# A conditional adapter on one Trainium2 core: the Wdd loads regrouped into 4 MB transfers over x_sb and the ring, and two chunks of x loaded apart

## The chip, the cores and the metric

The kernel runs on one core of one Trainium2 chip. The metric is the device time of one execution in microseconds, lower is better. Before the change it is 244.94 us, the median of 3 runs (244.87 to 246.79).

## The reference

For each of 16 batches a low-rank adapter is applied to x (512 positions by 512 features, float32). The two weight matrices of the adapter are themselves made from a condition vector of 128 numbers per batch:

```python
dWd = ((h_lang @ Wdd.T + bdd) * 0.1).reshape(B, 128, 512)
dWu = ((h_lang @ Wdu.T + bdu) * 0.1).reshape(B, 512, 128)
down = relu(einsum('bld,bnd->bln', x, Wd + dWd) + bd)
up = einsum('bln,bdn->bld', down, Wu + dWu) + bu
return x + up
```

Wdd and Wdu have 65,536 rows of 128 numbers, 33.55 MB each. x is 16.78 MB in and 16.78 MB out. These four make up nearly all of the 101.84 MB that the kernel moves.

## The kernel before, in words

Everything is float32. The features are cut into 4 chunks of 128 (c = 0 to 3), the batches into groups of 6, 6 and 4 (g = 0, 1, 2). `x_sb` (128 KB in each partition) holds all of x and, after the additions, all of the output. The work has three stages.

*Down weights.* Wdd is 32 tiles of 1 MB, used as 16 pairs p. `gen_wdd(p)` (lines 153 to 160) waits for the pair, then makes 8 products of it with the condition into `gen_ps`, and counts `generated`. VectorE (`weights`, lines 268 to 282) transposes `gen_ps` (L276), which frees it for the next pair (`gen_free`), then scales, adds the base weights and writes 32 columns of `neck` (L279), and counts `weights_ready`. Four pairs fill the weights of one chunk c for all 16 batches. The pairs come through 4 slots of 2 MB that lie in the upper half of `x_sb` (L86 to L92, L115 to L119): pair p is loaded once pair p - 4 has been multiplied. As the slots are emptied the region is handed over to x.

*Down products.* `down(first, end, c, n)` (lines 172 to 181) multiplies chunks c to c + n - 1 of the given batches by `neck`, adding up in one of 6 banks `main_ps`. It needs the weights of the chunk and the load of x. After the fourth chunk ScalarE's relu overwrites `neck` with the result (L342).

*Up.* Wdu comes as 32 tiles of 1 MB through `ring` (5 slots of 1 MB, L109 to L113; tile t is loaded once tile t - 5 has been multiplied, counted by `wdu_used`). `gen_wdu(m)` (L162 to L170) multiplies tiles 2m and 2m + 1, VectorE writes `wu`. `ups` (L183 to L191) makes the outputs, VectorE adds x and the bias in place (L295, `add_xs`), and `store` (L94 to L99) sends the result out.

The order of each engine's work is written out by hand. SyncE's (SP's) queue carries all loads of Wdd, x and Wdu, and three stores late; ScalarE's (ACT's) queue carries the condition and small biases (`small`, L334), the base weights (`bases[0]`, L335, and `bases[1]` at L339, once pair 14 has been multiplied) and ten stores. SP's order is in `loads_and_stores` (L115 to L145): the 16 pairs with x of group 0 between them, `x(1,0,2)` and Wdu tiles 0 and 1 after pair 12 (`generated` 13), `x(1,2,2)` and tiles 2 and 3 after pair 13, `x(2,0,2)` and tiles 4 and 5 after pair 14, `x(2,2,2)` after pair 15, then the other Wdu tiles, each behind its wait for the ring. Here `x(g,c,n)` is n chunks from c of group g in one transfer. TensorE's order is in `products` (L193 to L259): pairs 0 to 11; then the down products of group 0 with pairs 12 to 15 between them (L199 to L212); group 1 (L214, L217) with `gen_wdu(0)` between; and so on to `ups(3, 0, 16)` (L259).

Of the kernel before, what the change touches and what calls it, by code (L numbers as in the profile page):

```python
# [5 lines left out]
BATCH, SEQ, DIM, NECK, COND = 16, 512, 512, 128, 128  # L6
P = 128
DCH = DIM // P
# [7 lines left out]
BANK = 512  # L16
PER = BANK // QUAD
TILE = NQ * BANK
TILES = NECK * DIM // TILE
PAIRS = TILES // 2  # L20
CH_TILES = TILES // DCH
CH_PAIRS = PAIRS // DCH
RING = 5
SLOTS = 4
MAIN_BANKS = 6
DELTA_SCALE = 0.1


def build(nc, wdd, wdu, bases, small, x, out):
# [4 lines left out]
    with ExitStack() as ctx:  # L34
# [3 lines left out]
        def sem(name):  # L38
            return ctx.enter_context(nc.semaphore(name))


        x_sb = sbuf("x_sb", [P, BATCH * DCH * SEQ])
# [4 lines left out]
        ring = sbuf("ring", [P, RING, TILE])  # L47
# [3 lines left out]
        cond_t = small_sb[:, 0:QUAD]  # L51
        bd_col = small_sb[:, QUAD:QUAD + 1]
        BU = QUAD + 1
        raw = wu[:, 1].rearrange("p b n -> p (b n)").rearrange("p (k n) -> p k n", k=4)
# [4 lines left out]
        bases_loaded = sem("bases_loaded")  # L59
        up_bases_loaded = sem("up_bases_loaded")  # L60
        small_loaded = sem("small_loaded")
        wdd_loaded = [sem(f"wdd_loaded{n}") for n in range(SLOTS)]
        wdu_loaded = [sem(f"wdu_loaded{n}") for n in range(RING)]
        x_loaded = [[sem(f"x_loaded{g}_{c}") for c in range(DCH)] for g in range(GROUPS)]
        base_made = sem("base_made")
        generated = sem("generated")
# [16 lines left out]
            return x_at(g, c, b - FIRST[g], 1)  # L83


        def wdd_slot(s):  # L86
            at = BATCH * DCH * SEQ // 2 + s * 2 * TILE
            return x_sb[:, at:at + 2 * TILE]

        def wdd_cols(s, h, j):  # L90
            at = BATCH * DCH * SEQ // 2 + (s * 2 + h) * TILE + j * BANK
            return x_sb[:, at:at + BANK]  # L92

        def store(eng, c, g, b, n):  # L94
# [6 lines left out]
        def loads_and_stores(sp):  # L101
            def load_x(g, c, n):

                at = (FIRST[g] * DCH + c * GROUP[g]) * SEQ * P
                size = n * GROUP[g] * SEQ
                sp.dma_start(x_sb[:, at // P:at // P + size],
                             x[at:at + P * size].rearrange("(p n) -> p n", p=P)).then_inc(x_loaded[g][c], 16)

            def load_wdu(t):  # L109
                if t >= RING:  # L110

                    sp.wait_ge(wdu_used, t - RING + 1)
                sp.dma_start(ring[:, t % RING, :], wdu[t]).then_inc(wdu_loaded[t % RING], 16)  # L113

            for p in range(PAIRS):  # L115
                if p >= SLOTS:

                    sp.wait_ge(generated, p - SLOTS + 1)
                sp.dma_start(wdd_slot(p % SLOTS), wdd[p]).then_inc(wdd_loaded[p % SLOTS], 16)  # L119
                if p == 11:  # L120
                    load_x(0, 0, 2)
                if p == 13:
                    load_x(0, 2, 1)
            load_x(0, 3, 1)

            sp.wait_ge(generated, PAIRS - 3)
            load_x(1, 0, 2)
            load_wdu(0)
            load_wdu(1)
            sp.wait_ge(generated, PAIRS - 2)  # L130
            load_x(1, 2, 2)
            load_wdu(2)
            load_wdu(3)
            sp.wait_ge(generated, PAIRS - 1)
            load_x(2, 0, 2)
            load_wdu(4)
            load_wdu(5)
            sp.wait_ge(generated, PAIRS)
            load_x(2, 2, 2)
            for t in range(6, TILES):  # L140
                load_wdu(t)

            store(sp, 1, 1, 0, 6)
            store(sp, 1, 2, 0, 4)
            store(sp, 2, 0, 0, 6)  # L145

        def products(pe):
            def gen_free(p):
                if p > 0:

                    pe.wait_ge(gen_turned, p)

            def gen_wdd(p):
                gen_free(p)
                pe.wait_ge(wdd_loaded[p % SLOTS], 16 * (p // SLOTS + 1))
                for h in range(2):
                    for j in range(NQ):
                        last = nc.tensor.matmul(gen_ps[QUAD * j:QUAD * j + QUAD, h * BANK:h * BANK + BANK],  # L158
                                                cond_t, wdd_cols(p % SLOTS, h, j), start=True, stop=True)
                last.then_inc(generated, 1)  # L160

            def gen_wdu(m):  # L162
                gen_free(PAIRS + m)
                for h in range(2):
                    t = 2 * m + h
                    pe.wait_ge(wdu_loaded[t % RING], 16 * (t // RING + 1))
                    for j in range(NQ):
                        last = nc.tensor.matmul(gen_ps[QUAD * j:QUAD * j + QUAD, h * BANK:h * BANK + BANK],  # L168
                                                cond_t, ring[:, t % RING, j * BANK:(j + 1) * BANK], start=True, stop=True)
                    last.then_inc(wdu_used, 1)  # L170

            def down(first, end, c, n):

                for b in range(first, end):
                    if c == 0 and b >= MAIN_BANKS:
                        pe.wait_ge(relu_done, b - MAIN_BANKS + 1)
                    for k in range(c, c + n):
                        last = nc.tensor.matmul(main_ps[b % MAIN_BANKS][:, :], neck[:, b, k * NECK:(k + 1) * NECK],  # L178
                                                x_col(k, b), start=(k == 0), stop=(k == DCH - 1))
                    if c + n == DCH:  # L180
                        last.then_inc(down_done, 1)

            def ups(c, first, end):  # L183
                for b in range(first, end):
                    u = c * BATCH + b
                    if u < MAIN_BANKS:
                        pe.wait_ge(relu_done, BATCH - MAIN_BANKS + u + 1)
                    else:
                        pe.wait_ge(out_ready, u - MAIN_BANKS + 1)
                    nc.tensor.matmul(main_ps[(BATCH + u) % MAIN_BANKS][:, :], wu[:, c % 2, b, :],  # L190
                                     neck[:, b, :], start=True, stop=True).then_inc(up_done, 1)  # L191

            pe.wait_ge(small_loaded, 16)  # L193
            for p in range(12):
                gen_wdd(p)

            pe.wait_ge(weights_ready, PAIRS // 2)
            pe.wait_ge(x_loaded[0][0], 16)
            down(0, 2, 0, 2)  # L199
            gen_wdd(12)  # L200
            down(2, 4, 0, 2)
            gen_wdd(13)
            down(4, 6, 0, 2)
            gen_wdd(14)
            pe.wait_ge(weights_ready, 3 * PAIRS // 4)
            pe.wait_ge(x_loaded[0][2], 16)
            down(0, 3, 2, 1)
            gen_wdd(15)
            down(3, 6, 2, 1)
            pe.wait_ge(weights_ready, PAIRS)  # L210
            pe.wait_ge(x_loaded[0][3], 16)
            down(0, 6, 3, 1)  # L212
            pe.wait_ge(x_loaded[1][0], 16)
            down(6, 12, 0, 2)  # L214
            gen_wdu(0)
            pe.wait_ge(x_loaded[1][2], 16)
            down(6, 12, 2, 2)  # L217
            gen_wdu(1)
            pe.wait_ge(x_loaded[2][0], 16)
            down(12, 16, 0, 2)  # L220
            gen_wdu(2)
            pe.wait_ge(x_loaded[2][2], 16)
            down(12, 14, 2, 2)
            gen_wdu(3)
            down(14, 16, 2, 2)
            gen_wdu(4)


            pe.wait_ge(weights_ready, PAIRS + CH_PAIRS)
            ups(0, 0, 4)  # L230
            gen_wdu(5)
            ups(0, 4, 8)
            gen_wdu(6)
            ups(0, 8, 12)
            gen_wdu(7)
            ups(0, 12, 16)
            gen_wdu(8)

            pe.wait_ge(weights_ready, PAIRS + 2 * CH_PAIRS)
            ups(1, 0, 4)  # L240
            gen_wdu(9)
            ups(1, 4, 8)
            gen_wdu(10)
            ups(1, 8, 12)
            gen_wdu(11)
            ups(1, 12, 16)
            gen_wdu(12)

            pe.wait_ge(weights_ready, PAIRS + 3 * CH_PAIRS)
            ups(2, 0, 4)  # L250
            gen_wdu(13)
            ups(2, 4, 9)
            gen_wdu(14)
            ups(2, 9, 13)
            gen_wdu(15)
            ups(2, 13, 16)

            pe.wait_ge(weights_ready, PAIRS + 4 * CH_PAIRS)
            ups(3, 0, 16)  # L259
# [72 lines left out]

        def activations_and_stores(act):
            act.dma_start(small_sb[:, :], small).then_inc(small_loaded, 16)  # L334
            act.dma_start(raw[:, 0:2, :], bases[0]).then_inc(bases_loaded, 16)  # L335
            act.wait_ge(small_loaded, 16)

            act.wait_ge(generated, PAIRS - 1)
# [67 lines left out]
```

## Time and profile before

| what | value |
|---|---|
| time, median of 3 runs | 244.94 us (244.87 to 246.79) |
| the profiled execution's own time | 246.46 us |
| its span, first to last instruction | 245.0 us |
| TensorE (PE) products, busy | 192.9 us (79%) |
| VectorE (DVE), busy | 118.5 us (48%) |
| ScalarE (ACT), busy | 12.3 us (5%) |
| mean granted clock of TensorE | 0.902 |
| moved by DMA | 101.84 MB, mean 416 GB/s |

All times below are microseconds from the start of the profiled execution's span. A busy share is a mean over the whole span; what a stage waits for is read from rows of that stage. In a table of windows, the DMA share is the mean busy share of the core's 16 DMA engines, and PEclk is the granted clock of TensorE (1.00 is 2.4 GHz, 0.50 is 1.2 GHz).

### The profile page before, as it was taken

To read this page: it belongs to the slowest core of one execution; us is meant where nothing else is said; L and a number is where in the kernel's file an instruction comes from. 1 tells how busy PE (TensorE), PEld (TensorE's weight loads), DVE (VectorE), ACT (ScalarE), POOL (GpSimd) and SP (SyncE) were. 2 spreads that over 40 slices of the span, in tenths; PEclk is the share of its full clock that TensorE was granted. 3 is DMA by queue.
4 is the path that set the end of the run, shared out by engine and by line. 5 is a ranking of instruction groups with operands and counts; after the bars stand their busy time and mean duration, and the time that the engine had idled before them with its cause. 6 is when DMAs were issued, how large, how long until landed. Compare 5 with 4: busy or idle time off the path is not lost.

```text
span 245.0 us, 1846 instructions
## 1 busy us (share of the span) xinstructions
PE 192.9 (79%) x768; PEld 63.9 (26%) x768; DVE 118.5 (48%) x130; ACT 12.3 (5%) x17; POOL 0.2 (0%) x4
## 2 busy tenths in 40 slices
PE   0527554554619979969999999999957999999990
PEld 0001011111103323424343433333312333333440
DVE  0043653435430334310030333789963798989981
ACT  0000000000000002330033013000000000000000
POOL 0000000000000000000000000000000000000000
PEclk9985897569776999988999999999995999999997
DMA  6999999999999999999999999999999999999998
GB/s 245 413 445 428 428 428 428 425 428 428 425 433 428 423 428 431 441 396 461 391 428 437 411 421 419 411 405 400 372 429 425 429 426 424 424 429 425 426 395 338
DMA packets 10231, 101.84 MB, mean 416 GB/s; under 512 B 1264, under 2 KB 1264, under 8 KB 1776
## 3 DMA queue, kind: packets, MB, share of 16 engines
q1 hardware_dynamic: 8352, 88.08, 85.6%
q10 hardware_dynamic: 1872, 13.65, 13.4%
q8 instruction: 6, 0.10, 0.2%
q14 instruction: 1, 0.01, 0.0%
HBM read 84.95 MB, written 16.78 MB: 415 GB/s over the span
## 4 chain that ended last, share of the span: by engine, by line
PE 56%; DMA 39%; DVE 2%; issue 0%; ACTq 0%; SPq 0%
PE main_ps L190 21%; DMA x_sb<-x 21%; PE main_ps L178 18%; PE gen_ps L168 11%; DMA ring<-wdu 6%; DMA x_sb<-wdd 6%; PE gen_ps L158 6%; DMA wu<-bases 6%; DVE turned L276 2%; DVE x_sb L295 0%; DVE base L263 0%; ACTq L334 0%; SPq L119 0%
## 5 line engine op out<-in xcount | busy, mean ns | idle before, releaser
L276 DVE STREAM_TRANSPOSE turned<-gen_ps 128x1024 f32<-128x1024 f32 x32 | 40.0, 1250 | 97.5 <-PE gen_ps L168 50.3
L158 PE MATMUL gen_ps<-x_sb,small_sb 128*32 128x512 f32 x256 | 41.8, 783 | 34.4 <-DMA x_sb<-wdd 15.5
L178 PE MATMUL main_ps<-x_sb,neck 128*128 128x512 f32 x128 | 62.1, 637 | 7.5 <-DMA x_sb<-x 7.5
L190 PE MATMUL main_ps<-neck,wu 128*128 128x512 f32 x128 | 59.6, 614 | 0.0
L295 DVE SCALAR_TENSOR_TENSOR x_sb<-main_ps,small_sb,x_sb 128x512 f32<-128x512 f32 x64 | 44.5, 746 | 1.8 <-PE main_ps L190 0.3
L178 PEld LDWEIGHTS main_ps<-x_sb,neck 128*128 128x128 f32 x128 | 24.9, 202 | 44.8 <-issue 41.1
L168 PE MATMUL gen_ps<-ring,small_sb 128*32 128x512 f32 x256 | 32.1, 613 | 4.5 <-DMA ring<-wdu 4.5
L190 PEld LDWEIGHTS main_ps<-neck,wu 128*128 128x128 f32 x128 | 23.9, 194 | 36.6 <-issue 30.6
L158 PEld LDWEIGHTS gen_ps<-x_sb,small_sb 128*32 128x32 f32 x256 | 8.6, 127 | 66.3 <-issue 29.8
L279 DVE SCALAR_TENSOR_TENSOR wu<-turned,base 128x512 f32<-128x512 f32 x16 | 16.9, 1057 | 0.6
L279 DVE SCALAR_TENSOR_TENSOR neck<-turned,base 128x512 f32<-128x512 f32 x16 | 16.7, 1043 | 0.6
L168 PEld LDWEIGHTS gen_ps<-ring,small_sb 128*32 128x32 f32 x256 | 6.5, 110 | 26.9 <-issue 21.0
L342 ACT ACTIVATE neck<-main_ps,small_sb 128x512 f32<-128x512 f32 x16 | 11.0, 688 | 47.6 <-PE main_ps L178 47.6
L263 DVE SCALAR_TENSOR_TENSOR base<-wu 128x512 f32<-128x512 f32 x2 | 1.4, 692 | 21.2 <-DMA wu<-bases 21.2
L342 ACT ACT_TABLE_LOAD x1 | 1.3, 1283 | 93.4 <-PE gen_ps L158 93.4
L395 POOL MEMSET const-bfloat16-1.0<- 128x1 bf16 x1 | 0.1, 102 | 0.0
L395 POOL MEMSET const-uint8-127<- 128x1 uint8 x1 | 0.1, 102 | 0.0
L395 POOL MEMSET const-float32-0.0<- 128x1 f32 x1 | 0.1, 99 | 0.2 <-issue 0.2
L395 POOL MEMSET const-float32-1.0<- 128x1 f32 x1 | 0.1, 99 | 0.0
## 6 DMA issues: line engine op xcount, KB each, us to landing
x_sb<-wdd SPq DMA_DIRECT2D x16, 2048.0 KB, 17.8
ring<-wdu SPq DMA_DIRECT2D x32, 1024.0 KB, 12.2
x_sb<-x SPq DMA_DIRECT2D x3, 3072.0 KB, 27.4
out<-x_sb ACTq DMA_DIRECT2D x6, 1536.0 KB, 10.2
x_sb<-x SPq DMA_DIRECT2D x2, 2048.0 KB, 27.7
x_sb<-x SPq DMA_DIRECT2D x2, 1536.0 KB, 30.6
out<-x_sb SPq DMA_DIRECT2D x2, 1536.0 KB, 14.4
out<-x_sb ACTq DMA_DIRECT2D x2, 1024.0 KB, 9.1
```

Of the source, the lines that this page charges most:

```text
L158: last = nc.tensor.matmul(gen_ps[QUAD * j:QUAD * j + QUAD, h * BANK:h * BANK + BANK], cond_t, wdd_cols(p % SLOTS, h, j), start=True, stop= ...
L168: last = nc.tensor.matmul(gen_ps[QUAD * j:QUAD * j + QUAD, h * BANK:h * BANK + BANK], cond_t, ring[:, t % RING, j * BANK:(j + 1) * BANK], ...
L178: last = nc.tensor.matmul(main_ps[b % MAIN_BANKS][:, :], neck[:, b, k * NECK:(k + 1) * NECK], x_col(k, b), start=(k == 0), stop=(k == DCH ...
L190: nc.tensor.matmul(main_ps[(BATCH + u) % MAIN_BANKS][:, :], wu[:, c % 2, b, :], neck[:, b, :], start=True, stop=True).then_inc(up_done, 1)
L263: nc.vector.scalar_tensor_tensor(out=base[:, :], in0=raw[:, 2 * which + 1, :], scalar=DELTA_SCALE, in1=raw[:, 2 * which, :], op0=ALU.mult, ...
L276: nc.vector.transpose(turned[:, :], gen_ps[:, :]).then_inc(gen_turned, 1)
L279: nc.vector.scalar_tensor_tensor(out=dst, in0=delta, scalar=DELTA_SCALE, in1=base[:, col:col + 2 * PER].unsqueeze(1) .to_broadcast([P, BAT ...
L295: nc.vector.scalar_tensor_tensor(out=x_col(c, b), in0=main_ps[(BATCH + u) % MAIN_BANKS][:, :], scalar=small_sb[:, BU + c:BU + c + 1], in1= ...
L342: nc.scalar.activation(neck[:, b, :], main_ps[b % MAIN_BANKS][:, :], ACT.Relu, bias=bd_col)\
L395: nc = bacc.Bacc("TRN2", target_bir_lowering=False, num_devices=1, dynamic_dma_scratch_size=1024)
```

## The change

1. Wdd pairs 0 to 13 are loaded as 7 transfers of 4 MB (k = 0 to 6, two pairs each, a row of 32 KB in each partition), into 4 slots that are all of `x_sb`; transfer k goes to slot 0, 1, 2, 3, 1, 2, 3. Pairs 14 and 15 are loaded by themselves (2 MB each) into slots 0 to 3 of `ring`, with two semaphores of their own.
2. `bases[0]` is the first transfer on SP's queue; before it was the second on ACT's.
3. SP's waits for `generated` change: k = 4 behind 4, k = 5 behind 6, then `x(0,0,2)`, k = 6 behind 8, `x(0,2,1)`, pairs 14 and 15 and `x(0,3,1)` behind 10, `x(1,0,1)` and `x(1,1,1)` behind 12, Wdu tiles 0 and 1 and `x(1,2,2)` behind 15, all else behind 16.
4. `x(1,0,2)` becomes two loads, and TensorE does `down(6, 12, 0, 1)` after the first and `down(6, 12, 1, 1)` after the second.
5. TensorE's order for group 0 changes: `down(0, 6, 0, 2)` in one piece, then pairs 12 and 13; three batches of chunk 2, pair 14, the other three, pair 15.

The host lays the arrays out to match.

```diff
 CH_TILES = TILES // DCH
 CH_PAIRS = PAIRS // DCH
 RING = 5
+
 SLOTS = 4
+SLOT_OF = [0, 1, 2, 3, 1, 2, 3]
 MAIN_BANKS = 6
 DELTA_SCALE = 0.1

...
         up_bases_loaded = sem("up_bases_loaded")
         small_loaded = sem("small_loaded")
         wdd_loaded = [sem(f"wdd_loaded{n}") for n in range(SLOTS)]
+        wdd_end_loaded = [sem(f"wdd_end_loaded{n}") for n in range(2)]
         wdu_loaded = [sem(f"wdu_loaded{n}") for n in range(RING)]
         x_loaded = [[sem(f"x_loaded{g}_{c}") for c in range(DCH)] for g in range(GROUPS)]
         base_made = sem("base_made")
...
             return x_at(g, c, b - FIRST[g], 1)


-        def wdd_slot(s):
-            at = BATCH * DCH * SEQ // 2 + s * 2 * TILE
-            return x_sb[:, at:at + 2 * TILE]
-
-        def wdd_cols(s, h, j):
-            at = BATCH * DCH * SEQ // 2 + (s * 2 + h) * TILE + j * BANK
+        def wdd_slot(k):
+            at = SLOT_OF[k] * 4 * TILE
+            return x_sb[:, at:at + 4 * TILE]
+
+        def wdd_cols(p, h, j):
+            if p >= PAIRS - 2:
+                return ring[:, 2 * (p - PAIRS + 2) + h, j * BANK:(j + 1) * BANK]
+            at = (SLOT_OF[p // 2] * 4 + p % 2 * 2 + h) * TILE + j * BANK
             return x_sb[:, at:at + BANK]

         def store(eng, c, g, b, n):
...
                     sp.wait_ge(wdu_used, t - RING + 1)
                 sp.dma_start(ring[:, t % RING, :], wdu[t]).then_inc(wdu_loaded[t % RING], 16)

-            for p in range(PAIRS):
-                if p >= SLOTS:
-
-                    sp.wait_ge(generated, p - SLOTS + 1)
-                sp.dma_start(wdd_slot(p % SLOTS), wdd[p]).then_inc(wdd_loaded[p % SLOTS], 16)
-                if p == 11:
-                    load_x(0, 0, 2)
-                if p == 13:
-                    load_x(0, 2, 1)
+            def load_wdd(k):
+
+                at = k * 4 * TILE * P
+                sp.dma_start(wdd_slot(k), wdd[at:at + 4 * TILE * P].rearrange("(p n) -> p n", p=P))\
+                    .then_inc(wdd_loaded[SLOT_OF[k]], 16)
+
+            def load_wdd_end(e):
+
+                at = (PAIRS - 2 + e) * 2 * TILE * P
+                sp.dma_start(ring[:, 2 * e:2 * e + 2, :], wdd[at:at + 2 * TILE * P]
+                             .rearrange("(p t n) -> p t n", p=P, t=2)).then_inc(wdd_end_loaded[e], 16)
+
+            sp.dma_start(raw[:, 0:2, :], bases[0]).then_inc(bases_loaded, 16)
+            for k in range(SLOTS):
+                load_wdd(k)
+            for k in range(SLOTS, 6):
+
+                sp.wait_ge(generated, 2 * (k - 3) + 2)
+                load_wdd(k)
+            load_x(0, 0, 2)
+            sp.wait_ge(generated, 8)
+            load_wdd(6)
+
+            sp.wait_ge(generated, 10)
+            load_x(0, 2, 1)
+            load_wdd_end(0)
+            load_wdd_end(1)
             load_x(0, 3, 1)
-
-            sp.wait_ge(generated, PAIRS - 3)
-            load_x(1, 0, 2)
+            sp.wait_ge(generated, 12)
+            load_x(1, 0, 1)
+            load_x(1, 1, 1)
+
+            sp.wait_ge(generated, PAIRS - 1)
             load_wdu(0)
             load_wdu(1)
-            sp.wait_ge(generated, PAIRS - 2)
             load_x(1, 2, 2)
+            sp.wait_ge(generated, PAIRS)
             load_wdu(2)
             load_wdu(3)
-            sp.wait_ge(generated, PAIRS - 1)
             load_x(2, 0, 2)
             load_wdu(4)
             load_wdu(5)
-            sp.wait_ge(generated, PAIRS)
             load_x(2, 2, 2)
             for t in range(6, TILES):
                 load_wdu(t)
...

             def gen_wdd(p):
                 gen_free(p)
-                pe.wait_ge(wdd_loaded[p % SLOTS], 16 * (p // SLOTS + 1))
+                if p >= PAIRS - 2:
+                    pe.wait_ge(wdd_end_loaded[p - PAIRS + 2], 16)
+                else:
+                    pe.wait_ge(wdd_loaded[SLOT_OF[p // 2]], 16 * (p // 2 // SLOTS + 1))
                 for h in range(2):
                     for j in range(NQ):
                         last = nc.tensor.matmul(gen_ps[QUAD * j:QUAD * j + QUAD, h * BANK:h * BANK + BANK],
-                                                cond_t, wdd_cols(p % SLOTS, h, j), start=True, stop=True)
+                                                cond_t, wdd_cols(p, h, j), start=True, stop=True)
                 last.then_inc(generated, 1)

             def gen_wdu(m):
...

             pe.wait_ge(weights_ready, PAIRS // 2)
             pe.wait_ge(x_loaded[0][0], 16)
-            down(0, 2, 0, 2)
+            down(0, 6, 0, 2)
             gen_wdd(12)
-            down(2, 4, 0, 2)
             gen_wdd(13)
-            down(4, 6, 0, 2)
-            gen_wdd(14)
             pe.wait_ge(weights_ready, 3 * PAIRS // 4)
             pe.wait_ge(x_loaded[0][2], 16)
             down(0, 3, 2, 1)
+            gen_wdd(14)
+            down(3, 6, 2, 1)
             gen_wdd(15)
-            down(3, 6, 2, 1)
             pe.wait_ge(weights_ready, PAIRS)
             pe.wait_ge(x_loaded[0][3], 16)
             down(0, 6, 3, 1)
             pe.wait_ge(x_loaded[1][0], 16)
-            down(6, 12, 0, 2)
+            down(6, 12, 0, 1)
+            pe.wait_ge(x_loaded[1][1], 16)
+            down(6, 12, 1, 1)
             gen_wdu(0)
             pe.wait_ge(x_loaded[1][2], 16)
             down(6, 12, 2, 2)
...

         def activations_and_stores(act):
             act.dma_start(small_sb[:, :], small).then_inc(small_loaded, 16)
-            act.dma_start(raw[:, 0:2, :], bases[0]).then_inc(bases_loaded, 16)
             act.wait_ge(small_loaded, 16)

             act.wait_ge(generated, PAIRS - 1)
...

     chunks = np.asarray(x).transpose(0, 2, 1).reshape(BATCH, DCH, P, SEQ)
     pieces = [(FIRST[g], GROUP[g], (2, 1, 0, 3), chunks[:, c:c + n])
-              for g, c, n in ((0, 0, 2), (0, 2, 1), (0, 3, 1), (1, 0, 2), (1, 2, 2), (2, 0, 2), (2, 2, 2))]
+              for g, c, n in ((0, 0, 2), (0, 2, 1), (0, 3, 1), (1, 0, 1), (1, 1, 1), (1, 2, 2), (2, 0, 2), (2, 2, 2))]
     arrays = {
-        "wdd": lay(wdd.reshape(PAIRS, 2, COND, TILE).transpose(0, 2, 1, 3).reshape(PAIRS, COND, 2 * TILE)),
+        "wdd": np.concatenate([wdd[t:t + n].transpose(1, 0, 2).ravel()
+                               for t, n in [(4 * k, 4) for k in range(7)] + [(28, 2), (30, 2)]]),
         "wdu": lay(wdu.reshape(TILES, COND, TILE)),
         "bases": lay(np.stack([np.concatenate(bases[0:2], axis=1), np.concatenate(bases[2:4], axis=1)]).reshape(2, P, 2, DIM)),
         "small": lay(np.concatenate([np.asarray(cond_256).T, pad, bd[:, None], bu.reshape(DCH, P).T], axis=1)),
```

## Rows read from the trace of the kernel before

**Rows 1.** The page, the span in 40 slices of 6.1 us: GB/s moved.

```profile
GB/s 245 413 445 428 428 428 428 425 428 428 425 433 428 423 428 431 441 396 461 391 428 437 411 421 419 411 405 400 372 429 425 429 426 424 424 429 425 426 395 338
```

**Rows 2.** The page, DMA queues (q1 is SP's, q10 is ACT's).

```profile
q1 hardware_dynamic: 8352, 88.08, 85.6%
q10 hardware_dynamic: 1872, 13.65, 13.4%
```

**Rows 3.** Windows: length, busy time and instructions by engine, PEclk, DMA share, GB/s.

```profile
0.00:5.00 5.00, 0.00 (x0) 0.00 (x0) 0.00 (x0) 0.00 (x0) 0.20 (x4) 1.00 0.62 205
5.00:70.00 65.00, 34.13 (x192) 6.73 (x192) 28.17 (x25) 0.00 (x0) 0.00 (x0) 0.79 1.01 428
...
122.00:150.00 28.00, 28.00 (x103) 10.80 (x100) 7.95 (x7) 5.50 (x8) 0.00 (x0) 1.00 1.01 423
150.00:175.00 25.00, 25.00 (x110) 8.46 (x112) 20.17 (x25) 1.38 (x2) 0.00 (x0) 1.00 1.00 398
...
235.00:245.00 10.00, 4.37 (x11) 1.63 (x9) 4.52 (x7) 0.00 (x0) 0.00 (x0) 0.82 0.85 352
```

**Rows 4.** The chain that ended last, in order of time: start, length, what.

```profile
48.41 23.90 DMA x_sb<-x
...
80.62 27.38 DMA x_sb<-x
...
170.06 15.44 DMA ring<-wdu
...
222.86 16.52 PE main_ps L190 x38
```

**Rows 5.** Timeline of TensorE's products, 8 to 133 us: start, length, what.

```profile
22.09 3.64 PE L158 MATMUL gen_ps<-x_sb,small_sb 128*32 128x512 f32 x16 [1.37 <-DVE turned L276]
27.10 1.92 PE L158 MATMUL gen_ps<-x_sb,small_sb 128*32 128x512 f32 x16 [1.37 <-DVE turned L276]
30.40 1.92 PE L158 MATMUL gen_ps<-x_sb,small_sb 128*32 128x512 f32 x16 [1.37 <-DVE turned L276]
...
72.44 6.26 PE L178 MATMUL main_ps<-x_sb,neck 128*128 128x512 f32 x8 [5.38 <-DMA x_sb<-x]
78.63 1.92 PE L158 MATMUL gen_ps<-x_sb,small_sb 128*32 128x512 f32 x16
80.49 3.70 PE L178 MATMUL main_ps<-x_sb,neck 128*128 128x512 f32 x8
...
90.97 1.92 PE L158 MATMUL gen_ps<-x_sb,small_sb 128*32 128x512 f32 x16 [1.30 <-DMA x_sb<-wdd]
...
95.86 1.92 PE L158 MATMUL gen_ps<-x_sb,small_sb 128*32 128x512 f32 x16 [0.20 <-DMA x_sb<-wdd]
97.72 8.19 PE L178 MATMUL main_ps<-x_sb,neck 128*128 128x512 f32 x18
108.04 12.26 PE L178 MATMUL main_ps<-x_sb,neck 128*128 128x512 f32 x24 [2.13 <-DMA x_sb<-x]
...
122.09 10.57 PE L178 MATMUL main_ps<-x_sb,neck 128*128 128x512 f32 x24
```

**Rows 6.** VectorE's timeline after pair 15.

```profile
97.84 1.25 DVE L276 STREAM_TRANSPOSE turned<-gen_ps 128x1024 f32<-128x1024 f32 x1 [2.55 <-PE gen_ps L158]
99.13 1.06 DVE L279 SCALAR_TENSOR_TENSOR neck<-turned,base 128x512 f32<-128x512 f32 x1
```

**Rows 7.** Windows, as in rows 3, around the starts at 72.44 and 108.04 us.

```profile
108.00:112.00 4.00, 3.96 (x6) 1.66 (x7) 0.00 (x0) 0.00 (x0) 0.00 (x0) 0.57 1.09 459
...
72.00:78.00 6.00, 5.56 (x7) 2.38 (x8) 0.00 (x0) 0.00 (x0) 0.00 (x0) 0.53 0.99 423
```

**Rows 8.** Timeline of TensorE's products of Wdu, 168 to 188 us.

```profile
168.93 1.93 PE L168 MATMUL gen_ps<-ring,small_sb 128*32 128x512 f32 x16
...
174.41 1.92 PE L168 MATMUL gen_ps<-ring,small_sb 128*32 128x512 f32 x16
...
185.53 1.94 PE L168 MATMUL gen_ps<-ring,small_sb 128*32 128x512 f32 x8 [3.75 <-DMA ring<-wdu]
```

## The prediction

> **What bounds the kernel now.** I read the moved bytes first, then windows, the chain, and TensorE's timeline. The GB/s line [rows 1] stands near 428 from the second slice to the last two, whatever the engines do: the kernel is limited by its transfers. From 5 to 70 us the DMA engines are taken fully (share 1.01) at 428 GB/s [rows 3]. At that rate 101.84 MB take 101.84 / 0.428 = 237.9 us of a span of 245.0. So 7.1 us in all are not spent moving bytes at 428, and they can be placed. 0 to 5 us: 205 GB/s, lost 5 x (1 - 205/428) = 2.6 us. 122 to 150 us: 423 GB/s, lost 0.3. 150 to 175 us: 398 GB/s, lost 25 x (1 - 398/428) = 1.8. The last 10 us: 352 GB/s, lost 1.8 [all rows 3]. That is 6.5; the rest is spread. No reordering can win more than these, less what the start and the last store always cost.
>
> The stretch 150 to 175 us is the interesting one. TensorE is busy without a gap there, and its steps of two Wdu tiles start at 168.93 and 174.41, 5.48 us apart [rows 8]. Two tiles are 2.10 MB, and 2.10 MB / 5.48 us = 383 GB/s: the ring of 5 tiles is full, a load waits for TensorE to use a tile, and the queue runs thin. Then the stores start, and TensorE in its turn waits for a tile that was issued at 170.06 and lands at 185.50 [rows 4, 8]. From there the chain is TensorE's with hardly a wait, to 222.86 + 16.52 = 239.38 [rows 4], then the last addition and store. So the end hangs on when that tile lands; that hangs on the bytes ahead of it at 428 GB/s and on how far TensorE had run ahead by 150 us; and that on when it began the down products of group 1's last two chunks: 122.09 [rows 5].
>
> **The change part by part.** *Packets.* One row of a partition is one packet, and each transfer has 16 more, for its semaphore. SP's queue took 85.6% of 16 x 245 us for 8352 packets and 88.08 MB, ACT's 13.4% for 1872 and 13.65 MB [rows 2]. Taking a price for each packet and one for each byte, the two lines give: 3355.5 us = 8352 a + 88.08 MB b, and 525.3 us = 1872 a + 13.65 MB b, so a = 9 ns; with the rounding of the shares, 5 to 13 ns. Wdd was 16 transfers x (128 + 16) = 2304 packets, and is 9 x 144 = 1296; the split load of x adds 144. Net 864 fewer, 54 on each of the 16 engines: 54 x 9 ns = 0.5 us of DMA time (0.3 to 0.7; nothing if a row of 32 KB, which this trace does not have, is cut in two). I take 0.5.
>
> *Start.* `bases[0]` (0.52 MB) moves ahead of Wdd on SP's queue; its bytes are the same, on the same engines, so nothing by itself. But the first product waits for 4 MB. `x(0,0,2)` lands at 48.41 + 23.90 = 72.31 [rows 4], behind 0.52 + 12 x 2.10 + 3.15 = 28.84 MB; the order of bytes up to there is unchanged, so transfer k lands at 72.31 - 3.15/0.428 - (5 - k) x 9.8: k = 0 at 16.0, then 25.8, 35.6, 45.4, 55.2, 65.0. The first pair starts near 16 us, some 7 later than before. What hides that is the queue: 4 transfers are issued without a wait and last until about 43 (they land at 45.4; a transfer lands some 2 us after its bytes: 72.31 - 2.6 - 28.84/0.428 = 2.3).
>
> *SP's waits.* Each now guards more, so I look at whether the queue ever runs dry. A pair costs 5.01 us at the low clock (22.09 to 27.10), 3.30 at the high [rows 5]; at the low one: `generated` 4 at 34.7 (k = 4 issued; queue lasts to 43), 6 at 44.7 (to 53), 8 at 54.5 (to 70), 10 at 64.5 (to 80), 12 at 74 (to 97). 15 and 16 follow below at 95 and 99 (to 105 and 118). At the tightest place 8 us are spare; past that each us late is a us of idle DMA and, since DMA sets the end, a us of time. SP's issues (9 of Wdd instead of 16, one more of x) are hidden by the same queue. I take 0, bounds 0 to +2.
>
> *Group 0 in another order.* A down product of one batch and chunk is two instructions. Four of them (x8) take 3.70 at the high clock, twelve (x24) 10.57, some 0.9 each; a pair of Wdd takes 1.86 (78.63 to 80.49) [rows 5]. After an idle of 5.38 us the clock was 0.53 of full from 72 to 78 [rows 7], and the first four cost 6.26, 2.6 too much [rows 5]. So: `down(0,6,0,2)` 72.0 + 10.5 + 2.6 = 85.1. Pairs 12 and 13 back to back: 85.1 + 3.3 + 1.9 = 90.3 (both loaded at about 82, 8.5 us before pair 14). Three batches of chunk 2: 93.0. Pair 14 (loaded by 90.97 [rows 5]): 94.9. Three more: 97.6. Pair 15 (loaded by 95.86): 99.4. Now there is a new wait: the weights of pair 15 need 1.25 + 1.06 [rows 6], to 101.8, where before the last three batches of chunk 2 lay in this gap (nine products from 97.72 on, 8.19 in all [rows 5]). Behind it on TensorE stands `down(0,6,3,1)`: 101.8 + 5.4 = 107.2, before 105.9. This part alone is a loss of 1.3.
>
> *x in two loads.* Before, TensorE idled until `x(1,0,2)` landed at 80.62 + 27.38 = 108.00 [rows 4] and then paid for a lower clock: 0.57 of full from 108 to 112 [rows 7], 12.26 for the twelve products where 10.57 is the full-clock price [rows 5], 1.7 lost. After, the first half lands 1.57/0.428 = 3.7 earlier, about 104, the second at 107.5. TensorE comes at 107.2, finds one, and the other while it works: 107.2 + 10.5 = 117.8 without the gap, `gen_wdu(0)` to 119.7. `x(1,2,2)` comes behind two tiles, 5.24 MB after the second half: 108.0 - 0.4 + 12.2 = 119.9. So TensorE begins it at 119.9 instead of 122.09: 2.2 us ahead. Should the clock fall at the new gap of 2.4 us as it did at 108 after one of 2.13, 1.7 of this go: 0.5 ahead. The Trainium skill speaks for that case ("TensorE: Matmul & The Clock Gate", section "HAM oscillation — how this bites in real kernels": waits between bursts of products bring the low clock back each time); the rows show one gap of this size and one fall.
>
> *What the lead is worth.* TensorE ahead by 0.5 to 2.2 frees ring slots that much earlier, so the stretch 150 to 175 gets back between 0.5 and all of its 1.8. I take 1.1, nearer the middle as both clocks are open. The tile of 185.5 lands 0.5 + 1.1 = 1.6 earlier, and what follows is TensorE's own run, unchanged in length. TensorE still waits for that tile, somewhat longer than now.
>
> **Sum.** 246.46 for the profiled execution (span 245.0 and 1.46 around it) less 1.6 is 244.9. Its own time is 1.5 above the median; I take the same 1.6 off the median: 244.94 - 1.6 = 243.3. That the faster runs may already hold part of the lead is a reason to look upward in the range.
>
> **Rivals.** *Packets alone*: the clock falls at the new gap, or early in group 0, TensorE's lead is nil, and only 0.5 is left: 244.4. For it: a new wait stands on the path of TensorE. Against it: the old gap and its 1.7 go.
>
> *All of it*: the full lead, the 1.8 of 150 to 175, the 0.3 before it and some 0.5 of the tail come back with the 0.5: 244.94 - 3.1 = 241.8. Against it: it needs every product at the high clock, and the stores still crowd the ring.
>
> *Slower, TensorE late into group 1*: `down(0,6,0,2)` runs in one piece right after an idle stretch. If all its 12 products run at the low clock (6.26/4 = 1.57 each, 18.8 in all) it ends at 90.8 instead of 85.1, and all behind it moves: `x(1,2,2)` begun at 119.9 + 5.7 - 0.2 + 1.7 at most, 127, 5 later than now. It decides once this start is past 122.1; from there the ring waits for TensorE sooner, at 383 instead of 428 GB/s, and up to those 5 us come on the end, of which the 3.75 wait at 185 [rows 8] takes back part: +3, 247.9. Against it: at 72 the low clock ended before 78.6, where the next pair took 1.92, the high price [rows 5].
>
> *A price for each transfer*: a transfer lands 2.3 us after its bytes (above). If the queue stood still for that time at each, 6 fewer transfers (7 of Wdd gone, one of x added) would save 14: 231. Against it: 2 MB at 428 GB/s are 4.9 us, and the rate of rows 3 over 65 us leaves no room for 2.3 more on each; and 231 is below the 237.9 us of the bytes alone. The Trainium skill has such a price, about 2.0 us beside the bytes ("DMA: Bandwidth & Descriptors", section "Anatomy of one DMA — SWDGE (gpsimd) path", there for transfers that GpSimd issues); by it the saving would be 12. This trace does not agree with it for queued transfers, by the same 428 GB/s.
>
> **How the numbers follow.** Forecast 0.47, packets alone 0.26, all of it 0.18, slower 0.07, a price for each transfer 0.02. A measurement of this kernel can tell about 1% (2.4 us) from no change. Faster by over 1% (below 242.5): 0.18 + 0.02 = 0.20. Slower by over 1% (above 247.4): most of the slower case, 0.05. Within: 0.75. The likeliest case by itself runs from 0.3 + 0.5 to 0.7 + 1.8 saved: 242.4 to 244.1. The range from 241.6 to 245.9 holds the first three cases and the nearer part of the slower one, with 1 us above the median for a queue that runs dry once.
>
> **What would show it.** Right: the first pair near 16 us; SP's queue at 428 GB/s throughout 5 to 70 us; 7,488 packets on SP's queue plus 144 for `bases[0]`; `x(1,2,2)` begun near 120 to 121.5 with no wait of TensorE near 108; more than 398 GB/s from 150 to 175; a wait for a ring tile still there, ended near 184. Wrong: a slice below 380 GB/s before 100 us (the queue ran dry); `x(1,2,2)` begun after 122; or a rate above 430 from 5 to 70, which would mean that rows of 32 KB move faster than I have reckoned.

## The result, and the profile after

The changed kernel takes 243.78 us (median of 18 runs, 243.46 to 245.9); the kernel before, beside it, 244.91 (18 runs, 244.62 to 246.79). The ratio is 0.994, 95% interval 0.9919 to 0.9961. The forecast was 243.3, range 241.6 to 245.9, no change by more than 1%. One thing is needed to read what follows: the times of the kernel before lie in two clusters, near 244.8 and near 246.5, and the profile shown ahead of the prediction, at 246.46, is from the upper one; where a number of the lower one is meant, it is 244.77, the median of those 11 of the 18 runs.

The profiled execution after took 243.64 us, span 242.2. From the page of the changed kernel, the rate in 40 slices and the two queues:

```profile
GB/s 306 433 433 433 433 433 433 430 422 433 437 424 414 430 425 418 432 415 445 406 433 430 413 422 419 419 422 429 430 424 424 431 417 424 422 432 425 426 394 348
...
q1 hardware_dynamic: 7632, 88.61, 86.5%
q10 hardware_dynamic: 1728, 13.13, 12.9%
```

Against [rows 1] two things differ at once: the first slice is 306 instead of 245, and slices 2 to 7, where 4 MB transfers of Wdd run, stand at 433, where slices 4 to 7 before stand at 428. The packets of SP's queue are 7632, the 7488 + 144 of the forecast [rows 2]. Windows of the changed kernel (length, busy time and instructions by engine, PEclk, DMA share, GB/s; a window counts all bytes of a packet where the packet starts, so with rows of 32 KB, one on each of 16 engines, it can be off by some 0.5 MB, which is 8 GB/s over 65 us):

```profile
0.00:5.00 5.00, 0.00 (x0) 0.00 (x0) 0.69 (x1) 0.00 (x0) 0.20 (x4) 1.00 0.82 305
5.00:70.00 65.00, 32.75 (x192) 6.41 (x192) 25.90 (x23) 0.00 (x0) 0.00 (x0) 0.87 0.99 428
...
150.00:175.00 25.00, 23.87 (x109) 7.74 (x102) 20.06 (x25) 0.13 (x1) 0.00 (x0) 1.00 1.01 425
```

150 to 175 us is at 425 instead of 398 [rows 3]. TensorE's products (start, length, what):

```profile
14.09 3.64 PE L184 MATMUL gen_ps<-x_sb,small_sb 128*32 128x512 f32 x16 [14.09 <-DMA x_sb<-wdd]
...
71.17 10.54 PE L204 MATMUL main_ps<-x_sb,neck 128*128 128x512 f32 x24 [1.79 <-DMA x_sb<-x]
...
99.01 15.69 PE L204 MATMUL main_ps<-x_sb,neck 128*128 128x512 f32 x36 [2.69 <-DMA x_sb<-x]
114.63 1.92 PE L194 MATMUL gen_ps<-ring,small_sb 128*32 128x512 f32 x16
118.95 10.57 PE L204 MATMUL main_ps<-x_sb,neck 128*128 128x512 f32 x24 [2.40 <-DMA x_sb<-x]
...
183.08 1.93 PE L194 MATMUL gen_ps<-ring,small_sb 128*32 128x512 f32 x8 [2.80 <-DMA ring<-wdu]
...
220.03 16.58 PE L216 MATMUL main_ps<-neck,wu 128*128 128x512 f32 x38
```

The twelve products of `down(0,6,0,2)` ran at the high clock from the start (10.54), after an idle of 1.79 us where it was 5.38 before [rows 5]. The last two chunks of group 1 begin at 118.95 instead of 122.09 [rows 5], and TensorE had waited 2.40 us for them: here the transfers are late, not TensorE. The tile that landed at 185.50 [rows 4] lands at 183.03, and the rest is TensorE's run to the end, as before, but for one wait of 0.42 us at 201.72.

That reads like the forecast, and 246.46 - 243.64 = 2.8 us between the two profiles is more than it. But the medians differ by 1.1, and 11 of the 18 runs before lie near 244.8, not 246.5. The means, 245.43 and 244.03, differ by 1.4: before, 7 of 18 runs were late (246 or more), after only 3 of 18 (245 or more). So the question for the runs: which of the three, start, packets and lead (TensorE being earlier than the transfers need it), is in the 1.1, and which in the 1.4?

### The profile page after: what moved, and what is told of

Read it like the earlier page. It is cut to its first block, busy times and chain, and to the rows that moved or that the text cites. A ratio compares the mean times of both kernels' runs of the same rounds, so it can differ in the third digit from the quotient of the medians.

```text
span 242.2 us, 1840 instructions
## 1 busy us (share of the span) xinstructions
PE 186.2 (77%) x768; PEld 61.9 (26%) x768; DVE 118.3 (49%) x130; ACT 12.3 (5%) x17; POOL 0.2 (0%) x4
## 3 DMA queue, kind: packets, MB, share of 16 engines
q1 hardware_dynamic: 7632, 88.61, 86.5%
## 4 chain that ended last, share of the span: by engine, by line
DMA 48%; PE 47%; DVE 1%; SPq 1%; issue 0%
DMA x_sb<-x 24%; PE main_ps L216 18%; PE main_ps L204 16%; DMA x_sb<-wdd 13%; DMA ring<-wdu 11%; PE gen_ps L194 9%; PE gen_ps L184 5%; DVE turned L302 1%; SPq L123 0%; SPq L118 0%; DVE x_sb L321 0%; SPq L132 0%
## 5 line engine op out<-in xcount | busy, mean ns | idle before, releaser
L184 PE MATMUL gen_ps<-x_sb,small_sb 128*32 128x512 f32 x224 | 36.6, 785 | 38.0 <-DMA x_sb<-wdd 25.6
L204 PE MATMUL main_ps<-x_sb,neck 128*128 128x512 f32 x128 | 57.0, 598 | 6.9 <-DMA x_sb<-x 6.9
L216 PE MATMUL main_ps<-neck,wu 128*128 128x512 f32 x128 | 58.8, 608 | 0.0
L194 PE MATMUL gen_ps<-ring,small_sb 128*32 128x512 f32 x256 | 32.3, 614 | 5.4 <-DMA ring<-wdu 5.4
L204 PEld LDWEIGHTS main_ps<-x_sb,neck 128*128 128x128 f32 x128 | 23.7, 190 | 40.5 <-issue 32.8
L184 PEld LDWEIGHTS gen_ps<-x_sb,small_sb 128*32 128x32 f32 x224 | 7.2, 130 | 66.3 <-issue 41.4
L194 PEld LDWEIGHTS gen_ps<-ring,small_sb 128*32 128x32 f32 x256 | 6.4, 109 | 28.1 <-issue 20.7
L184 PE MATMUL gen_ps<-ring,small_sb 128*32 128x512 f32 x32 | 3.8, 597 | 0.1
L184 PEld LDWEIGHTS gen_ps<-ring,small_sb 128*32 128x32 f32 x32 | 0.9, 109 | 2.8 <-issue 2.8
```

## Experiments

**One part undone at a time, and one alone.** First, the start. In a1 the base weights go back to ACT's queue:

```diff
-            sp.dma_start(raw[:, 0:2, :], bases[0]).then_inc(bases_loaded, 16)
...
             act.dma_start(small_sb[:, :], small).then_inc(small_loaded, 16)
+            act.dma_start(raw[:, 0:2, :], bases[0]).then_inc(bases_loaded, 16)
```

> The changed kernel with the base weights back on ScalarE's queue. Theory S (the start): in the first 5 us the changed kernel moved 305 GB/s against 205, and that is worth about 0.6 us; with the base weights back the first products wait for nothing new, the first 5 us fall back towards 205 GB/s, and the time is 244.3 to 244.5. Rival, as predicted (the same bytes on the same engines, so nothing): 243.8 within 0.2.

In b1 the kernel before gets that one move and nothing else.

> The kernel before with nothing but the base weights moved ahead of Wdd on SyncE's queue. Theory S: the first 5 us rise towards 300 GB/s and the time falls by about 0.6 us, 244.2 to 244.4. Rival (same bytes, nothing): 244.9 within 0.2.

Measured: a1 244.17 (243.93 to 245.52, 12 runs), 0.4 above the changed kernel; b1 244.16 (244.04 to 245.97, 12 runs), 0.6 under the lower cluster of before, which had no run below 244.52 in any comparison. b1 agrees with theory S; a1 lies between its two theories. So the order at the start is worth 0.4 to 0.6, which I had put at nothing. The first 5 us in a1, then in b1:

```profile
0.00:5.00 5.00, 0.00 (x0) 0.00 (x0) 0.00 (x0) 0.00 (x0) 0.20 (x4) 1.00 0.69 237
```

```profile
0.00:5.00 5.00, 0.00 (x0) 0.00 (x0) 0.69 (x1) 0.00 (x0) 0.20 (x4) 1.00 0.66 246
```

A window of 5 us is rough, as said above, and a1 with its 32 KB rows looks as good as b1. Added up from the packets in the traces, each packet's bytes spread over the time that it took, 28.76 MB had moved by 70 us in the kernel before, 28.82 in b3 (below) and 29.02 in b1; 29.29 in the changed kernel and 29.06 in a1. The move puts b1 ahead by 0.20 to 0.26 MB and the changed kernel by 0.23: 0.5 to 0.6 us at 428 GB/s, in line with the times. Where it comes from shows between 2 and 3 us, in the kernel before and then in b1:

```profile
2.00:3.00 1.00, 0.00 (x0) 0.00 (x0) 0.00 (x0) 0.00 (x0) 0.00 (x0) 1.00 0.54 115
```

```profile
2.00:3.00 1.00, 0.00 (x0) 0.00 (x0) 0.00 (x0) 0.00 (x0) 0.00 (x0) 1.00 0.83 289
```

The share of 0.54 does not mean that the engines stood half idle: 9 of the first 16 packets had started before 2 us and were still moving. Counted over the packets' own times the engines were busy 0.81 of that microsecond, and 0.85 in b1. But the packets were slow. From 1 to 3 us the kernel before started exactly those 16, one row of 16 KB each (queue, packets, MB, share of 16 engines):

```profile
q1 hardware_dynamic: 16, 0.26, 63.5%
```

63.5% of 2 us is 1.27 us for each, where the median of such rows is 0.61 later on. The first 16 rows took 1.25 on the mean in b3 (16 KB) and 1.93 in a1 (32 KB, 1.21 later), but only 0.28 in b1 and 0.30 in the changed kernel (4 KB, 0.16 later). Set against those later times, the rows that start before 6 us cost each engine 0.7 us too much in the kernel before, b3 and a1, and 0.3 to 0.4 in b1 and the changed kernel: most of the gain, though not all of it. Is it the row length, or that the base weights left ACT's queue? b3 takes them off ACT's queue but puts them behind the first pair:

```diff
                 sp.dma_start(wdd_slot(p % SLOTS), wdd[p]).then_inc(wdd_loaded[p % SLOTS], 16)
+                if p == 0:
+                    sp.dma_start(raw[:, 0:2, :], bases[0]).then_inc(bases_loaded, 16)
...
-            act.dma_start(raw[:, 0:2, :], bases[0]).then_inc(bases_loaded, 16)
```

> The kernel before with the base weights on SyncE's queue behind the first pair of Wdd, so that ScalarE's queue holds only the small constants at the start, and the first packets are rows of 16 KB as before. If the first packets' size makes the start (they took 1.49 us instead of 0.61 there, rows of 4 KB lose less): the first 5 us stay near 205 GB/s and the lower cluster near 244.75. If it was the base weights on a second queue: the first 5 us rise to 240 or more and the lower cluster falls to 244.15, as in b1_bases_sp.

Measured 244.83 (244.63 to 246.75, 12 runs; ratio to before 0.9999, interval 0.9964 to 1.0033), and in its window 2 to 3 us:

```profile
2.00:3.00 1.00, 0.00 (x0) 0.00 (x0) 0.00 (x0) 0.00 (x0) 0.00 (x0) 1.00 0.65 148
```

So leaving ACT's queue is not it; what is first in SP's queue is. That it is the length of the first rows agrees with all three, but no other first transfer was tried, and why first rows are slow is not shown.

Second, the packets. a2 issues each 4 MB as two of 2 MB into the same places; TensorE's waits count both halves (that line and the host's layout are left out here):

```diff
-                at = k * 4 * TILE * P
-                sp.dma_start(wdd_slot(k), wdd[at:at + 4 * TILE * P].rearrange("(p n) -> p n", p=P))\
-                    .then_inc(wdd_loaded[SLOT_OF[k]], 16)
+                for i in range(2):
+                    at = (2 * k + i) * 2 * TILE * P
+                    sp.dma_start(wdd_slot(k)[:, i * 2 * TILE:(i + 1) * 2 * TILE],
+                                 wdd[at:at + 2 * TILE * P].rearrange("(p n) -> p n", p=P))\
+                        .then_inc(wdd_loaded[SLOT_OF[k]], 16)
```

> The changed kernel with each 4 MB transfer issued as two of 2 MB (rows of 16 KB), all waits as they are. Packet theory (9 ns a packet): 7 x 144 = 1008 packets more, 63 on each engine, 0.6 us: 244.3 to 244.4, and the rate from 10 to 40 us falls by about 1%. Rival (packets cost nothing, the gain came from the start and from TensorE's lead): 243.8 within 0.2.

Measured 244.41 (244.22 to 244.93, 12 runs): +0.63 for 63 packets on each engine, 10 ns each. The packets themselves agree: a row of 32 KB takes 1.213 us (median), two rows of 16 KB 2 x 0.612, and a semaphore's packet 9 ns; 56 times 11 ns and 7 times 9 make 0.68 us on each engine. By 70 us a2 has moved 0.26 MB less than the changed kernel, 0.6 us. Its page shows 426 to 432 in slices 2 to 8 instead of 430 to 433, at 8640 packets:

```profile
GB/s 273 429 429 432 429 429 429 426 429 432 436 425 429 424 426 416 423 422 444 405 428 437 413 421 422 413 428 429 431 420 425 429 422 421 426 423 426 426 401 347
...
q1 hardware_dynamic: 8640, 88.61, 86.6%
```

Third, the split of x. a3 loads `x(1,0,2)` at once and does both chunks after it:

```diff
-            load_x(1, 0, 1)
-            load_x(1, 1, 1)
+            load_x(1, 0, 2)
...
-            down(6, 12, 0, 1)
-            pe.wait_ge(x_loaded[1][1], 16)
-            down(6, 12, 1, 1)
+            down(6, 12, 0, 2)
```

> The changed kernel with the first two chunks of group 1's x in one load again. Lead theory, as predicted: TensorE idles before that load lands near 106.6 us, may fall to the low clock there, begins the last two chunks of group 1 up to 1.8 us after 118.95, and 0.5 to 1.1 us come on the time: 244.3 to 244.9. Rival (TensorE waited 2.40 us for the next load at 118.95 anyway, so the split is worth nothing in most executions): 243.8 within 0.2.

Measured 243.60 (243.42 to 243.96, 7 runs). TensorE waits 0.44 us for the whole load, and begins the last two chunks at 119.25:

```profile
106.89 10.57 PE L203 MATMUL main_ps<-x_sb,neck 128*128 128x512 f32 x24 [0.44 <-DMA x_sb<-x]
117.39 1.92 PE L193 MATMUL gen_ps<-ring,small_sb 128*32 128x512 f32 x16
119.25 10.57 PE L203 MATMUL main_ps<-x_sb,neck 128*128 128x512 f32 x24
```

Within 0.2 us the split is worth nothing, as the rival said. Both kernels once more, side by side:

> The changed kernel once more, beside a3_more on one chip: 243.7 for most executions, one in six near 245.

> The changed kernel with one load for the first two chunks of group 1, as a3_one_x, beside after_more. If the split costs its 144 packets (9 on each engine, 0.08 us) and gives nothing: 0.05 to 0.15 below after_more, and not more executions near 245 than there. If the split guards against a low clock in group 1: more executions near 245.

after_more 243.74 (243.56 to 245.48, 12 runs; 0.9934, interval 0.9905 to 0.9964), a3_more 243.61 (243.53 to 244.07, 9 runs; 0.9923, interval 0.9895 to 0.9951). So the changed kernel without its split lies 0.13 below the one with it, too little to be clear of noise, and has none of the executions at 244.7 or more that the changed kernel had in 3 of these 12.

**What the lead is worth.** The kernel before was profiled again as it is:

> The kernel before, unchanged, profiled once more: its times lie in two clusters, near 244.8 and near 246.5, and the profile shown was at 246.46. Lead theory: if this one falls into the lower cluster, TensorE begins the last two chunks of group 1 before 121 us (no low clock near 108) and the rate from 150 to 175 us is above 415 GB/s. Rival: the two clusters differ elsewhere (the clock after 183, or the transfers' own rate), and the start at 122 is the same in both.

It came at 244.77, span 243.3. TensorE's products, and one window:

```profile
108.09 10.57 PE L178 MATMUL main_ps<-x_sb,neck 128*128 128x512 f32 x24 [2.13 <-DMA x_sb<-x]
118.59 1.92 PE L168 MATMUL gen_ps<-ring,small_sb 128*32 128x512 f32 x16
120.45 10.57 PE L178 MATMUL main_ps<-x_sb,neck 128*128 128x512 f32 x24
...
184.40 1.94 PE L168 MATMUL gen_ps<-ring,small_sb 128*32 128x512 f32 x8 [3.14 <-DMA ring<-wdu]
```

```profile
150.00:175.00 25.00, 24.53 (x115) 7.81 (x113) 19.75 (x24) 0.69 (x1) 0.00 (x0) 1.00 1.01 425
```

The same idle of 2.13 us before 108.09 as in [rows 5], but this time the twelve products took 10.57 and not 12.26: the clock did not fall. TensorE begins the last two chunks 1.64 us sooner, and the stretch 150 to 175 us is at 425, without any change to the kernel. The rival is out for this pair: after the wait near 184 the clock is low in both, and the next eight products take 5.12 us in the first profile and 5.18 here. The two profiles of one program are 246.46 - 244.77 = 1.7 us apart. TensorE's last products end 1.26 of it apart (239.36 and 238.10), the rest lies in the last stores. I put the difference down to that one fall of the clock, and the doses below agree in size. A profile of b3, at 244.72, has no fall near 108 either (10.57). So, by these two profiles, an execution of the lower cluster had nothing left there to win. That every execution of the upper cluster has this fall is not shown; only the one was profiled.

How often it happens matters for the mean. Counting every comparison, 49 of 108 runs of the kernel before lay at 246 or more, and on the chip of d4 and d8 (below) it was 9 of 17, so that the median there was 246.09. Of the changed kernel 6 of 30 lay at 244.7 or more.

Then doses of lateness, in the changed kernel: products done over, on TensorE alone (8 in place of 4 in d8).

```diff
-            down(6, 12, 0, 1)
+            down(6, 11, 0, 1)
+            pe.wait_ge(relu_done, MAIN_BANKS)
+            for _ in range(4):
+                nc.tensor.matmul(main_ps[11 % MAIN_BANKS][:, :], neck[:, 11, 0:NECK], x_col(0, 11),
+                                 start=True, stop=True)
+            down(11, 12, 0, 1)
```

> The changed kernel with 4 products of chunk 0, batch 11, done over beforehand (the same values, written over by the real one): 3.5 us of TensorE's time, ahead of the second chunk of group 1. TensorE waited 2.40 us there for x, so the last two chunks of group 1 begin about 1.1 us late, near 120.1. Lead theory (a late TensorE leaves the ring full and the transfers thin from 150 us on): 243.8 to 244.3. Rival (the lead is worth nothing, the transfers alone set the end): 243.75 within 0.15.

> The same with 8 products, 7.0 us of TensorE's time: the last two chunks of group 1 begin near 123.6, 4.6 late. Lead theory: the rate from 150 to 175 us falls below 410 GB/s and the time rises by 1.5 to 3, 245.3 to 246.8. Rival (the transfers alone set the end): 243.75 within 0.2, with a shorter wait of TensorE near 183.

d4 246.58 (244.07 to 248.01, 10 runs; 1.000, interval 0.9959 to 1.0041), d8 248.35 (247.98 to 249.96, 4 runs; 1.0125, interval 1.0072 to 1.0179). Of each profile, first d4, then d8, the start of the last two chunks and the windows:

```profile
121.33 10.57 PE L204 MATMUL main_ps<-x_sb,neck 128*128 128x512 f32 x24
```

```profile
150.00:175.00 25.00, 24.72 (x109) 8.05 (x107) 20.20 (x25) 1.38 (x2) 0.00 (x0) 1.00 1.00 389
```

```profile
123.29 10.57 PE L204 MATMUL main_ps<-x_sb,neck 128*128 128x512 f32 x24
```

```profile
122.00:150.00 28.00, 28.00 (x112) 10.28 (x104) 6.86 (x6) 5.50 (x8) 0.00 (x0) 1.00 0.97 398
150.00:175.00 25.00, 25.00 (x107) 8.86 (x104) 19.89 (x23) 1.38 (x2) 0.00 (x0) 1.00 1.00 386
```

Lateness costs about a microsecond for each, or somewhat more: the start 2.4 and 4.3 us later than 118.95, the profiled spans 245.3 and 246.9 against 242.2, 3.1 and 4.7 longer. Both medians lie above what was expected (243.8 to 244.3 and 245.3 to 246.8). In d4, 4 of the 10 runs lay between 244.07 and 244.72, the others at 246.5 or more, and the profile, a late one, shows more than the dose:

```profile
71.32 12.23 PE L204 MATMUL main_ps<-x_sb,neck 128*128 128x512 f32 x24 [2.08 <-DMA x_sb<-x]
```

The clock fell at the start of group 0, after an idle of 2.08 us, and the twelve products took 12.23 instead of 10.54. `down(0,6,3,1)` began at 100.39 instead of 99.01. So of the 2.4 us of lateness some 1.2 are the dose (3.6 less the 2.40 that TensorE waited) and the rest is that fall. The four short runs had a mean granted clock of 0.946 to 0.962, the six long ones 0.925 to 0.940, which fits a dose that is almost free by itself and dear together with a fall; no short run was profiled. d8's profile has no such fall (10.54), so its 4.3 are the dose alone.

**The order of group 0.** c1 is a3 with TensorE's old order:

```diff
-            down(0, 6, 0, 2)
+            down(0, 2, 0, 2)
             gen_wdd(12)
+            down(2, 4, 0, 2)
             gen_wdd(13)
+            down(4, 6, 0, 2)
+            gen_wdd(14)
...
             down(0, 3, 2, 1)
-            gen_wdd(14)
-            down(3, 6, 2, 1)
             gen_wdd(15)
+            down(3, 6, 2, 1)
```

> The changed kernel with one load for the first two chunks of group 1 (as a3) and TensorE's old order for group 0. The old order hides the wait for pair 15's weights behind three products. If that wait matters: 243.4 to 243.5, 0.1 to 0.2 under a3's 243.6, and no execution near 245. Rival (TensorE is ahead of the transfers in either order): 243.6 within 0.1.

Measured 245.28 (244.52 to 246.31, 12 runs; ratio to before 0.9995, interval 0.9963 to 1.0027): 1.7 slower than a3, above both theories. Its products, and one window:

```profile
71.56 3.91 PE L203 MATMUL main_ps<-x_sb,neck 128*128 128x512 f32 x8
81.08 3.64 PE L183 MATMUL gen_ps<-x_sb,small_sb 128*32 128x512 f32 x16 [5.61 <-DMA x_sb<-wdd]
...
120.81 10.57 PE L203 MATMUL main_ps<-x_sb,neck 128*128 128x512 f32 x24
```

```profile
150.00:175.00 25.00, 25.00 (x115) 7.94 (x114) 19.83 (x25) 0.96 (x2) 0.00 (x0) 1.00 1.01 394
```

Pair 12 comes with pair 13 in one transfer, and so lands later than it did alone (it was multiplied at 78.63 [rows 5]). In the old order eight products stand behind it on TensorE, which idles 5.61 us with x at hand and then takes 3.64 for pair 12 at the low clock; the start moves to 120.81 and 150 to 175 us falls to 394. With transfers of 4 MB the old order loses 1.7.

**Beyond the change.** w1 is a3 with Wdu in 16 transfers of 2 MB, each into half of a ring of 4 tiles:

```diff
...
-                sp.dma_start(ring[:, t % RING, :], wdu[t]).then_inc(wdu_loaded[t % RING], 16)
+                sp.dma_start(ring[:, 2 * (m % 2):2 * (m % 2) + 2, :],
+                             wdu[m].rearrange("p (t n) -> p t n", t=2)).then_inc(wdu_loaded[m % 2], 16)
...
```

> A version beyond the change: one load for the first two chunks of group 1, and Wdu in 16 transfers of 2 MB (rows of 16 KB) into two double slots of the ring. Packet theory: 16 x 144 = 2304 packets fewer, 144 on each engine, 1.3 us off 243.6: 242.3, if the shallower ring (4 tiles instead of 5, freed two at a time) costs nothing. Rival: the ring runs thin, the rate from 150 to 175 us falls below 415 GB/s and takes 1 to 2 us back: 243.5 to 244.5.

252.19 (249.71 to 254.16, 6 runs; 1.024, interval 1.017 to 1.031), worse than either theory. Three windows, and one wait of TensorE's:

```profile
122.00:150.00 28.00, 28.00 (x106) 10.41 (x108) 6.85 (x6) 6.04 (x9) 0.00 (x0) 1.00 1.00 404
150.00:175.00 25.00, 21.50 (x92) 7.29 (x84) 19.74 (x24) 0.15 (x1) 0.00 (x0) 1.00 0.98 391
175.00:235.00 60.00, 54.27 (x206) 19.02 (x207) 43.44 (x54) 0.00 (x0) 0.00 (x0) 0.91 0.97 393
```

```profile
176.38 3.64 PE L189 MATMUL gen_ps<-ring,small_sb 128*32 128x512 f32 x16 [4.18 <-DMA ring<-wdu]
```

The rate is already at 404 from 122 to 150 us and stays at 393 from 175 to 235 (422 in the changed kernel), and TensorE waits 4.18 for one transfer. A shallower ring, freed in larger lumps, with the first tiles of Wdu in another order, costs far more than 2304 packets save; which of the three costs it was not separated.

## Why the prediction was right, and where it was not

The size came out: 1.1 us of 1.6, on the forecast side and inside 1%. Its parts did not, and that is partly luck: the start, put at nothing, gave about what the lead was to give.

*Packets*: right. 0.5 us at 9 ns each was forecast; a2 gives 0.63 for 63 on each engine, 10 ns, so the net 54 are 0.54. The rule of a price for each transfer is refuted with it: 7 more transfers cost 0.63, not 7 x 2.3 = 16. One sign was at odds with the packet term: "a rate above 430 from 5 to 70" was to mean that rows of 32 KB move faster than reckoned, but 0.5 us less in 65 is itself a rise from 428 to 431. The window 5 to 70 shows 428 in both kernels, the finer slices 2 to 7 show 433.

*Start*: the step that failed first. "its bytes are the same, on the same engines, so nothing by itself" leaves out that the first 5 us were at 205 GB/s, so not saturated, and that the order of what comes first can move them. I had the lost 2.6 us in the first paragraph and wrote them off as always paid. The runs show 0.4 (a1) to 0.6 (b1). The first pair began at 14.09, not near 16, and nothing hung on it, as reckoned.

*SP's waits*: right; after the first, no slice before 100 us falls below 414.

*Group 0 in another order*: "This part alone is a loss of 1.3" is wrong in sign. Its sum took over the 2.6 of low clock that followed an idle of 5.38 us before; now TensorE idled 1.79 us there and the clock stayed high (10.54). So `down(0,6,3,1)` began at 99.01, when x landed, and not at 101.8; the new wait for pair 15's weights lies within the same idle of 2.69 us. And the order it replaced would have cost 1.7 (c1), because pair 12 is now late. I had costed the old order with the old transfers.

*x in two loads*: the mechanism is there, its value is not. The second half of the load is waited for no more, but TensorE then waited 2.40 us at 118.95; without the split the start is 119.25 and the time no worse (a3). (The sum for the landing, 108.0 - 0.4 + 12.2, gives 119.8, not 119.9; 118.91 was measured.)

*What the lead is worth*: for the pair of profiles it is right, 1.7 us, and 425 instead of 398 GB/s. For an execution of the lower cluster it is nothing, since it had no fall of the clock near 108 (b0_again). The step that failed is in *Sum*: a gain worked out on a profiled execution 1.5 above the median was taken off the median whole, with the remark that "the faster runs may already hold part of the lead". By b0_again they held all of it. Start (0.4 to 0.6) and packets (0.54) make 0.9 to 1.1, and 244.77 - 243.78 = 1.0 is measured. The lead can show only in the mean, as late executions that became fewer: 1.4 less the 1.0 leaves some 0.4. That it is the lead that makes them fewer was not tested by itself.

The Trainium skill ("TensorE: Matmul & The Clock Gate", section "HAM oscillation — how this bites in real kernels") tells of a kernel whose products start at the low clock after each wait for a transfer, waits longer than 2.13 us. In this case the fall came in one of two profiles of the same kernel, after the same 2.13 us, and at group 0 of the changed kernel after 2.08 us (d4) but not after 1.79.

Not settled: why a few executions of the changed kernel (3 of 18 and 3 of 12) still lie at 244.7 or more, and none of a3's 16; no profile of such a one was taken. d4 shows one thing that can make an execution of this kernel late, a fall of the clock in group 0; in the changed kernel itself, going by its rows, TensorE's wait of 2.40 us before 118.95 would hide the 1.4 us that it costs.

## What to carry to other kernels

A kernel that moves bytes at its full rate gains where the rate is not full, or by fewer packets for the same bytes: list the places first, the start among them, and give each edit to one of them. A saving worked out on one profile counts only if the usual execution has the loss too; profile the same kernel twice before believing a clock effect. Where times lie in two clusters, give the mean and the share of each cluster beside the median, which can jump from one to the other. When transfers grow, what waits for them must be put later in the consumer's order, and the consumer's margin shrinks by what the transfers gain: beginning at 120.45 was soon enough for the transfers of the kernel before, 120.81 was not for those of c1.

## What was not expected of the hardware

What is first in a queue mattered: the first rows of 16 or 32 KB took about 0.7 us longer on each engine than such rows do later (1.27 instead of 0.61, 1.93 instead of 1.21), first rows of 4 KB 0.1 us longer (0.28 instead of 0.16). With the base weights first the whole kernel was 0.4 to 0.6 us faster. And the same idle of 2.13 us in the same program was followed by the low clock in one execution and not in another, 1.7 us apart.
